# Two of eight 456-wide one-hots of the fourth layer are made by ScalarE

### What does this kernel compute?

```python
row, col = (edge_index[0], edge_index[1])
xr = x[row]
xc = x[col]
messages = jnp.einsum('eu,ev,uvw->ew', xr, xc, W_tp)
out = jnp.zeros((x.shape[0], D), dtype=x.dtype).at[row].add(messages)
return out @ weight.T + bias
...
h = jnp.maximum(_layernorm(x, axis=-1), 0.0)
x = x + _L3_gnn_ref(h, edge_index, L3_gnn_W_tp, L3_gnn_weight, L3_gnn_bias)
```

### What does the change do?

VectorE makes the one-hots of tiles 0 to 5 of each group in the fourth layer. For tiles 6 and 7 ScalarE makes the distance of column number and target number with Abs, into a buffer of its own, and from it Relu(1 - distance), which is 1 at the target's column and 0 elsewhere. TensorE waits for ScalarE's semaphore before the first matmul of tile 6.

```diff
@@ -45,6 +45,7 @@
     PART_TOP = 16384.0
     EPS = 1e-5
     Q7, Q4 = 7, 4
+    MT = GT - 2
     SPAN7, SPAN4 = ROWS * BLOCKS // Q7, ROWS * BLOCKS // Q4
     K1, K2 = ea4_in.shape[1] + 1, ea8_in.shape[1] + 1
     ROUNDS = 3
@@ -185,6 +186,7 @@
         iota_i = yw[:, :, :, :].rearrange("p t k o -> p (t k o)")[:, 0:SPAN4].bitcast(i32)
         msg = [sb(f"msg{b}", [128, GT, F]) for b in range(2)]
         parts = [sb(f"parts{b}", [128, GT, 2 * F + 1], fp16) for b in range(2)]
+        away = [[bc[b][t][:, 0:SPAN7] for t in range(GT - MT)] for b in range(2)]
         spread = [sb(f"spread{b}", [128, GT, 128], fp16) for b in range(2)]
 
         spread7 = [oh[1][b][:, :, :].rearrange("p c e -> p (c e)")[:, 0:GT * 2 * Q7 * F]
@@ -263,6 +265,8 @@
         s_lo = sem("part_lo_made")
         s_sp = sem("parts_spread")
         s_om = sem("onehot_m_made")
+        s_aw = sem("distances_made")
+        s_oma = sem("onehot_m_made_by_scalar")
         s_sc = sem("group_scattered")
         s_tab = sem("table_written")
         s_mx = sem("maxima_made")
@@ -903,7 +907,7 @@
                     mm.then_inc(s_sc, 1)
                 return scatter_group
 
-            def scatters7(mbase, sbase):
+            def scatters7(mbase, sbase, shared=False):
 
                 def scatter_group(g, b, pair):
                     eng.wait_ge(s_om, mbase + g + 1)
@@ -911,6 +915,8 @@
                     first = isinstance(g, int) and g == 0
                     last = isinstance(g, int) and g == NG - 1
                     for t in range(GT):
+                        if shared and t == MT:
+                            eng.wait_ge(s_oma, g + 1)
                         for p in range(2):
                             mm = eng.matmul(acc[p][0:Q7 * F, 0:SPAN7],
                                             spread7[b][:, t, p, :, :].rearrange("p q f -> p (q f)"),
@@ -1062,7 +1068,7 @@
                     window_table(ROUNDS + 1, tabH, F)
                     skewed(eng, [(0, window_turns(ROUNDS + 2, s_red, L3_BASE, 4, 2 * F)),
                                  (1, window_gathers(L2_BASE, F, s_red, L3_BASE, 4, LOADS_3)),
-                                 (3, scatters7(OM3_BASE, NG))])
+                                 (3, scatters7(OM3_BASE, NG, True))])
                     sums7(1)
                 else:
                     skewed(eng, [(0, gathers(L3_BASE, (tabH,), 2, (0,), L3_BASE)),
@@ -1239,6 +1245,20 @@
                     eng.activation(tab_w[0:two_f, 7 * c * ROWS:7 * (c + 1) * ROWS],
                                    bank[c][0:two_f, 0:7 * ROWS // 2].bitcast(fp16), ACT.Copy).then_inc(s_td, 1)
 
+            def onehots_of_rest(base):
+
+                def rest_group(g, b, pair):
+                    wait_reuse(eng, s_sc, base, g, 1)
+                    for t in range(MT, GT):
+                        eng.activation(away[b][t - MT], iota_m[:, 0:SPAN7], ACT.Abs, scale=-1.0,
+                                       bias=ms[:, bass.ds(g * GT + t, 1)]).then_inc(s_aw, 1)
+                    for t in range(MT, GT):
+                        eng.wait_ge(s_aw, g * (GT - MT) + (t - MT + 1))
+                        ins = eng.activation(ohm[b][:, t, 0:SPAN7], away[b][t - MT], ACT.Relu, scale=-1.0,
+                                             bias=ones[:, 0:1])
+                    ins.then_inc(s_oma, 1)
+                return rest_group
+
             def store_table(k, tab, src):
 
                 eng.wait_ge(s_tf, k + 1)
@@ -1312,7 +1332,7 @@
                 if windows:
                     window_table(ROUNDS + 1, 2 * F)
                     skewed(eng, [(0, window_copies(L2_BASE, 2 * F)), (1, gathered_copies(L2_BASE, L3_BASE, s_lo)),
-                                 (1, hi)])
+                                 (1, hi), (2, onehots_of_rest(L3_BASE))])
                 else:
                     skewed(eng, [(0, hi)])
                 if windows:
@@ -1656,10 +1676,10 @@
                     ins.then_inc(s_sp, 1)
                 return spread_group
 
-            def onehot_m(base, m, span):
+            def onehot_m(base, m, span, tiles=GT):
                 def onehot_group(g, b, pair):
                     wait_reuse(eng, s_sc, base, g, 1)
-                    for t in range(GT):
+                    for t in range(tiles):
                         ins = eng.tensor_scalar(ohm[b][:, t, 0:span], iota_m[:, 0:span],
                                                 m[:, bass.ds(g * GT + t, 1)], None, ALU.is_equal)
                     ins.then_inc(s_om, 1)
@@ -1884,7 +1904,7 @@
                 table(tabH, Hn[:, :, :], H_SCALE, windows).then_inc(s_tab, 1)
                 if windows:
                     skewed(eng, [(2, low16(L3_BASE, gx, 1.0)),
-                                 (2, onehot_m(L3_BASE, ms, SPAN7)), (2, spread_parts(L3_BASE, NG))])
+                                 (2, onehot_m(L3_BASE, ms, SPAN7, MT)), (2, spread_parts(L3_BASE, NG))])
                 else:
                     skewed(eng, [(0, onehots(L3_BASE, 0, s_gat, L3_BASE, 4)), (1, select16(L3_BASE, s_lo)),
                                  (2, low16(L3_BASE, gx, 1.0)), (2, onehot_m(L3_BASE, m4s, SPAN4))])
```

### What does the profiler show before the change?

How to read it: one execution, slowest core, us unless ns; L and a number is a source line. 1 busy time by engine, 2 the same in 40 slices (tenths; PEclk the granted TensorE clock), 3 DMA queues, 4 the chain that set the end, 5 groups by cost and what they waited for, 6 DMA issues and landing times. The chain is left out here.

```text
span 3165.8 us, 91224 instructions
## 1 busy us (share of the span) xinstructions
PE 2557.7 (81%) x27610; PEld 2030.3 (64%) x27611; DVE 2372.8 (75%) x6524; ACT 871.8 (28%) x2665; POOL 1641.3 (52%) x1945
## 2 busy tenths in 40 slices
PE   0388878688888688886677776699999997999997
PEld 0376766577777677775666666566666665666666
DVE  3588888555555455555787887699999997999995
ACT  0266666322222122221111111122222222111111
POOL 3277777277776466773888887255555553000000
PEclk9888888689999689998999999699999998999997
DMA  6266655345544345553222322000000000111110
GB/s 78 62 168 165 166 160 160 85 103 119 123 116 96 76 106 116 119 123 71 64 69 69 71 69 59 12 22 20 22 22 22 20 22 16 32 31 30 31 31 6
DMA packets 300020, 233.63 MB, mean 74 GB/s; under 512 B 105740, under 2 KB 286892, under 8 KB 299948
## 3 DMA queue, kind: packets, MB, share of 16 engines
q1 hardware_dynamic: 251860, 225.94, 24.8%
q0 software_dynamic: 35296, 6.22, 5.3%
q10 hardware_dynamic: 12792, 0.55, 0.5%
HBM read 204.42 MB, written 28.11 MB: 73 GB/s over the span
## 5 line engine op out<-in xcount | busy, mean ns | idle before, releaser
L619 POOL DMA_INDIRECT g<-table_b,rows x765 | 789.2, 1032 | 204.8 <-issue 202.6
L915 PE MATMUL bank<-ohm,ohY 128*112 128x456 f16 x3264 | 670.7, 358 | 33.1 <-DVE ohY L1651 30.1
L915 PEld LDWEIGHTS bank<-ohm,ohY 128*112 128x112 f16 x3264 | 415.1, 130 | 244.1 <-DVE ohY L1651 32.4
L596 POOL TENSOR_TENSOR ohY<-parts,q7d 128x896 f16<-128x896 f16 x204 | 344.8, 1712 | 345.3 <-DVE parts L1641 345.3
L1663 DVE TENSOR_SCALAR ohm<-iota_m,m4s 128x456 f16<-128x456 f16 x1632 | 423.3, 335 | 19.0 <-PE bank L915 15.0
L765 PE MATMUL bank<-tabB,ohY 128*128 128x126 f16 x4896 | 408.0, 242 | 2.8 <-DVE ohY L1507 1.6
L765 PEld LDWEIGHTS bank<-tabB,ohY 128*128 128x128 f16 x4896 | 347.4, 105 | 40.3 <-issue 14.1
L619 POOL DMA_INDIRECT ohm<-table_h,rows x306 | 330.7, 1081 | 77.8 <-issue 75.2
L781 PE MATMUL bank<-tabH,ohY 128*128 128x224 f16 x2040 | 237.2, 277 | 129.9 <-DVE ohY L1507 120.7
L1530 DVE TENSOR_REDUCE g<-bank 128x36 f32<-128x504 f32 x306 | 206.2, 674 | 145.3 <-PE bank L765 145.3
L781 PEld LDWEIGHTS bank<-tabH,ohY 128*128 128x128 f16 x2040 | 202.3, 105 | 152.6 <-issue 128.0
(11 more groups left out here) (259 smaller groups left out, 3819.2 us busy)
## 6 DMA issues: line engine op xcount, KB each, us to landing
ohX<-onehots_x SPq DMA_DIRECT2D x408, 128.0 KB
ohX<-onehots_m SPq DMA_DIRECT2D x306, 128.0 KB
bcX<-rel_dst SPq DMA_DIRECT2D x102, 256.0 KB
bcY<-lo_src SPq DMA_DIRECT2D x155, 142.5 KB
bcY<-lo_src SPq DMA_DIRECT2D x103, 171.0 KB
bcX<-lo_src SPq DMA_DIRECT2D x100, 142.5 KB
onehots_x<-ohX SPq DMA_DIRECT2D x102, 128.0 KB
onehots_m<-ohX SPq DMA_DIRECT2D x102, 128.0 KB
```

The source lines that it names most:

```text
L596: ins = eng.tensor_tensor(spread7[b][:, :, p, :, :], parts[b][:, :, p * F:(p + 1) * F].unsqueeze(2).broadcast_to([128, GT, Q7, F]), q7s[:, ...
L619: eng.indirect_dma_start(dst[slot][:, t, :], None, tab[:, :], bass.IndirectOffsetOnAxis(at[:, b, t:t + 1], 0)) \
L915: mm = eng.matmul(acc[p][0:Q7 * F, 0:SPAN7], spread7[b][:, t, p, :, :].rearrange("p q f -> p (q f)"), ohm[b][:, t, 0:SPAN7], start=first a ...
```

### What were the times without the change?

| what | value |
|---|---|
| median of 3 runs | 3167.74 us (3156.84 to 3175.82) |
| the profiled execution's own time | 3167.54 us |
| its span | 3165.8 us |
| busy over the span: TensorE, VectorE, ScalarE, GpSimd | 81%, 75%, 28%, 52% |
| fourth layer, 2690 to 3112 us: TensorE, VectorE, ScalarE busy of 422 us | 394.98, 420.08, 68.72 |
| 2790 to 2890 us: TensorE, VectorE, ScalarE busy of 100 us | 93.82, 100.00, 16.38 |
| granted TensorE clock, 2790 to 2890 us | 1.00 |
| chain of waits, 2806 to 2824 us: VectorE one-hots, spread parts, issue | 43.7%, 28.2%, 16.6% |

### Did it help?

The edit saved 1.3% of the run time.

With the change the kernel took 3128.1 us (median of 6 runs, 3104.49 to 3131.84), against 3161.04 us for the kernel before in 6 runs (3153.91 to 3175.82). The quotient of the two medians is 0.9896; the ratio on record, that of the means (3121.61 and 3162.29 us), is 0.9871, with a 95% interval of 0.9827 to 0.9916: faster by 0.8% to 1.7%. The predicted step was 3167.74 to 3136, a ratio of 0.990.

A forecast was written before the change was run, and what follows sets the result against it. VectorE was taken to bound the fourth layer, with TensorE setting the pace after the change: 4.19 to about 3.85 us, 0.34 us for each of some 98 groups, 33 us, giving 3136 us (range 3122 to 3154).

The forecast's parts named there:

- What sets the pace before: Fourth layer's steady part: VectorE bounds it at 4.19 us a group, busy 100.00 of 100 us, TensorE close at 93.82.
- What sets the pace after: Fourth layer after the change: TensorE sets the pace, a group going from 4.19 to about 3.85 us.
- VectorE's new need: VectorE per group in the fourth layer: two one-hots fewer save about 0.5 us, leaving some 3.7 us.
- TensorE's own pace: TensorE per group in the fourth layer: 3.8 us on average with window turns, about 3.85 with the added semaphore wait.
- The step without a window turn: Fourth layer: two scatters at TensorE's own pace start 3.71 us apart when no window turn falls between.
- The turn: TensorE's window turn in every second step of the fourth layer: about 0.2 us more in that step.
- A semaphore wait that TensorE gained: One more wait inside each fourth-layer scatter, put at 0.03 us.
- A third is not realised: Of the 0.5 us a group taken off VectorE, a third would not come out as time.
- Four operations: ScalarE's added work per fourth-layer group, 456 columns each: 2.2 to 2.6 us, 3.3 us at most with its present work.
- The way to slower: Abs and Relu each need a 1283 ns table load per group, making the kernel about 3310 us; slower given 0.04.
- The clock: Granted clock in the fourth layer's steady stretch was 1.00 and should stay.

### Why was the prediction right in kind and too small in size?

The forecast was 3136 us, about 32 us less than before: a group of eight tiles from 4.19 to 3.85 us, over some 98 groups, 33 us. Measured were 3128.1 us, and 44.1 us less for the fourth layer's stage.

**What sets the pace before: right.** The forecast said VectorE, with TensorE close behind. With VectorE's two one-hots left out and nothing given to ScalarE, a group fell from 4.19 us to 3.71 and 3.83 us in turn; with ScalarE's four operations added and nothing taken from VectorE it stayed at 4.19.

**What sets the pace after: right.** The forecast said TensorE. Taking one more one-hot from VectorE left the pace where it was and gave VectorE waits of 0.19 to 0.29 us.

**VectorE's new need, put at some 3.7 us: right.** It is 3.70 us, which showed as the pace when TensorE did 14 matmuls a group instead of 16. (The forecast gave eight one-hots about 2.1 us to the next operation's start. The starts, 2810.17 and 2812.16, are 1.99 us apart, and a quarter of that is the 0.5 us it used.)

**TensorE's own pace, put at 3.85 us: this is the term that was mis-sized.** It is 3.77 us. The step without a window turn (a small transpose that TensorE does in every second step) was read rightly, 3.71 us. The turn was put at about 0.2 us more in its step, from the length of its neighbour transpose and a gap, and it costs 0.12 us (3.83 against 3.71): the turn's transpose is 0.18 us long, but its neighbour starts 0.11 us after it (2809.58 and 2809.69). Half of the error, 0.04 us a group, lies there. A semaphore wait that TensorE gained was put at 0.03 us, with no row behind the figure; without the wait the steps were the same, so it costs nothing that can be seen. The rest is rounding up, 3.84 to 3.85. A group therefore gained 0.42 us and not 0.34, and there are 100 steps behind the first and not 98: 42.4 us in place of 33.

**"A third is not realised": too dark.** VectorE was spared 4.19 - 3.70 = 0.49 us a group, and 0.42 of it, six parts in seven, came out as time.

**Not in the forecast:** 1.2 us in the first scatter (5.92 to 4.68 us), which may be chance, and 0.5 us because the first spread parts are ready earlier, with six one-hots ahead of them and not eight. With them the sum is 42.4 + 1.2 + 0.5 = 44.1 us, what the traces show.

**ScalarE: right, with room.** Four operations were put at 2.2 to 2.6 us a group and took 2.36. The page "ScalarE: Activation LUTs" of the Trainium skill, section on what a table load costs, gives 280 ns and 0.833 ns a column for an operation with a pointer bias, an estimate of 660 ns for 456 columns, and an overlap of about 93 ns between two in a row. The trace agrees, with 660 ns for one and 1.22 to 1.24 us for two.

**The way to slower, a table load for each of Abs and Relu: did not come.** The trace has two table loads of 1283 ns in the whole kernel, as before. The page "ScalarE: Activation LUTs" of the Trainium skill, section on table sets, says that abs and relu are in every set; the trace agrees, with no load among 408 operations of Abs and Relu.

**The clock: right for the steady part.** The granted clock was 1.00 from 2790 to 2890 us in both kernels.

**The main cause.** TensorE had been held back by VectorE. VectorE's work for a group fell from 4.19 us to 3.70, under TensorE's own 3.77, and the group fell to 3.77. Over the 100 steps behind the first one that is 418.6 us before and 376.2 after, 42.4 of the 44.1 us by which the stage became shorter. The windows from 2700 to 3030 us of the kernel before and of the changed one (us, then PE, PEld, DVE, ACT and POOL busy, PEclk, DMA share, GB/s) show the idle part of it:

```profile
2700.00:3030.00 330.00, 309.68 (x2643) 202.78 (x2642) 330.00 (x869) 55.01 (x198) 0.00 (x0) 1.00 0.11 32
```

```profile
2700.00:3030.00 330.00, 330.00 (x2942) 219.35 (x2941) 328.05 (x792) 258.35 (x570) 0.00 (x0) 1.00 0.12 35
```

TensorE was idle for 20.3 of 330 us, 0.26 us a group, and then not at all. That is less than the 0.42 us gained, because idle time is not all that a wait costs. Each scatter follows 16 small gathers, and with no wait it overlaps their end, by the ends that the profile models. First before, then after the change:

```profile
2809.36 0.56 PE L822 MATMUL bank<-win,ohX 128*128 128x16 f16 x16
...
2810.12 3.29 PE L915 MATMUL bank<-ohm,ohY 128*112 128x456 f16 x16 [0.20 <-DVE ohY L1651]
```

```profile
2809.79 0.56 PE L826 MATMUL bank<-win,ohX 128*128 128x16 f16 x16
...
2810.20 3.27 PE L921 MATMUL bank<-ohm,ohY 128*112 128x456 f16 x16
```

Before, the scatter starts 0.20 us after the gathers' end; after, it starts 0.15 us ahead of it and is 0.02 us shorter. Together that is 0.37 us, the gain of a step with a window turn (4.19 to 3.82).

**The whole kernel says less.** The medians lie 32.9 us apart, almost the forecast's 32, but that match is no evidence for its sum: the means lie 40.7 us apart, the interval of the ratio is some 27 to 55 us, and single traces of the stage show 44.1.

### What carries over to other kernels?

When a loop is bound by one engine and a second one is close, the gain of moving work is the distance to the second engine's own pace, and that pace can be read before the change: find a stretch, here at the start of the stage, where the second engine did not wait, and take the difference of two starts of the same operation. Do it for every kind of step that alternates, and don't add up lengths of small operations. The second engine's idle time is no measure of the gain either: here it was 0.26 us a group, and 0.42 was gained. Once the first engine's work lies under the second's, moving more from the first brings nothing: here a third one-hot off VectorE didn't.

### What did the runs show that had not been expected?

The first scatter of the layer runs at the low clock, for the whole of its length or for a part. The windows of the kernel before and of the changed one (us, PE busy, PEld busy, DVE busy, ACT busy, POOL busy, PEclk, DMA share, GB/s) show it:

```profile
2686.80:2692.60 5.80, 5.73 (x16) 3.26 (x16) 4.32 (x12) 0.32 (x1) 0.00 (x0) 0.53 0.00 0
2693.30:2697.00 3.70, 3.70 (x39) 2.45 (x36) 3.70 (x10) 0.60 (x2) 0.00 (x0) 1.00 0.11 35
```

```profile
2691.90:2694.60 2.70, 2.66 (x7) 1.56 (x8) 2.70 (x9) 2.56 (x5) 0.00 (x0) 0.50 0.04 14
2694.60:2696.50 1.90, 1.90 (x10) 1.12 (x8) 1.09 (x2) 0.00 (x0) 0.00 (x0) 0.94 0.00 0
```

A granted clock of 0.5 is the 1.2 GHz level, and 1.00 is 2.4 GHz. TensorE had stood idle for 3.22 us before this scatter in the one kernel and 2.73 us in the other, and had done only small matmuls before that. The same 16 matmuls took 5.92 us before, 4.68 with the change, 5.95 with six one-hots on VectorE and none on ScalarE, 6.05 with five and two, 5.49 with eight on VectorE and ScalarE's four operations added, and 4.73 with seven and one. So the time differs by more than a microsecond between traces, and no part of the change is seen to decide it; nor does the idle time, which was 2.73 us ahead of both the 4.68 and the 5.95 us. The 1.2 us in the result may be chance. Each kernel has one trace, so this isn't settled.

The untouched first three layers vary more than the change is worth. The copy of the third layer's sums began at 2635.7 us in one trace and at 2691.3 us in another, 55.6 us apart (on one chip 2642.0 and 2691.3), with the stage behind it repeatable within 1.3 us for the same pace. The traces say where it arises. The first layer, from ScalarE's square root in its normalisation near 109 us to that in the second layer's, took 1356.6 us in the shortest trace and 1415.4 in the longest. Measured the same way, the second layer took 510.0 to 516.8 us and the third 664.3 to 665.7. So it is the first layer that varies; no run here took up why.
